# The last attention as one block: the transport plan scaled by twelve 128-row products of four masked columns per half step, for both tiles, and divided on the output

### Which function is being tuned?

```python
def _sot(q):
    N = q.shape[-2]
    qn = q / (jnp.linalg.norm(q, axis=-1, keepdims=True) + 1e-08)
    C = 1.0 - jnp.einsum('bhnd,bhmd->bhnm', qn, qn)
    eye = jnp.eye(N, dtype=bool)
    C = jnp.where(eye, DIAG_VAL, C)
    log_K = -C / OT_REG
    log_marg = -jnp.log(jnp.float32(N))
    log_v = jnp.zeros(q.shape[:2] + (N,), dtype=q.dtype)
    for _ in range(SINKHORN_ITERS):
        log_u = log_marg - jax.nn.logsumexp(log_K + log_v[..., None, :], axis=-1)
        log_v = log_marg - jax.nn.logsumexp(log_K + log_u[..., :, None], axis=-2)
    log_T = log_u[..., :, None] + log_K + log_v[..., None, :]
    z = jnp.exp(log_T)
    z = z / jnp.max(z, axis=(-2, -1), keepdims=True)
    z = jnp.where(eye, 1.0, z)
    return z
...
attn = _sot(q)
attn = jax.nn.softmax(attn * scale, axis=-1)
out = jnp.einsum('bhnm,bhmd->bhnd', attn, v)
out = out.transpose(0, 2, 1, 3).reshape(B, N, C)
out = jnp.einsum('bnc,oc->bno', out, w_proj) + b_proj
```

### What was edited?

The four blocks become one, and both tiles go the same way through it, interleaved. In a half step each tile has twelve products, one for a head: the weights are the head's kernel matrix for all 128 rows (four sequences of 32), the moving side is the scale spread over four columns and masked so that column b holds only sequence b's rows. The result of head h lies in rows 32 (h mod 4), so the sums come out in another layout ("by heads") than they went in; odd half steps take a turned copy of the kernel matrix in that layout, made once by three transposes a tile. The first half step is a product with the mask itself. VectorE makes a reciprocal and a multiplication by the mask for each tile and half step. After the last half step the plan is weighed, divided by its largest entry and exponentiated; the softmax's sum is a 17th column of ones in the values and divides the output. The diagonal is a product with (exp(0.25) - 1) times the identity. Scores are taken as 48 products of 32x32 blocks and go through the exponential straight from PSUM. Values and output are no longer padded; the output bias is a row of the projection.

The diff's core, with the new block's functions (k.arrived waits for the weights; link waits for the instruction itself):

```diff
-def scale_kernel(k, mem, K, Z, eye):
...
-            for n in range(STEPS):
-                src, _ = ends(n)
-                pe.wait_ge(scaled.sem, scaled.after(n + 1))
-                for h in range(HEADS):
-                    for b in range(P // 32):
-                        rows = slice(32 * b, 32 * b + 32)
-                        last = pe.matmul(ps[rows, 0, h:h + 1], K[rows, 0, h, :], src[rows, h:h + 1], start=True, stop=True)
-                last.then_inc(sums_in.sem, 1)
...
-            def second_tile(n):
-
-                src, dst = ends(n)
-                along_rows(spread[:, own, :], src[:, own])
-                link(dve.tensor_tensor(product[:, :, :], K[:, 1, :, :], spread[:, own, :], ALU.mult))
-                link(dve.tensor_reduce(dst[:, own], product[:, :, :], AX.X, ALU.add))
-                link(dve.reciprocal(dst[:, own], dst[:, own]))
...
+        first_bank = lambda t: 0 if t else 4
+        sums = lambda t: ps[:, 4 + t, 256:256 + HEADS]
+        outputs = lambda t: ps[:, t, 0:HEADS * 17].rearrange("p (h d) -> p h d", d=17)
+        wide = lambda x: x.unsqueeze(2).broadcast_to([P, HEADS, 32])
+                def scores(t):
+                    pe.wait_ge(qt_ready.sem, qt_ready.after(t + 1))
+                    for g in range(G):
+                        for b in range(B):
+                            own = slice(g * P + 32 * b, g * P + 32 * b + 32)
+                            for j in range(J):
+                                rows, col = slice(32 * j, 32 * j + 32), 32 * g
+                                last = pe.matmul(ps[32 * b:32 * b + 32, first_bank(t) + j, col:col + 32], QT[rows, t, own], QT[rows, t, own], start=True, stop=True)
+                    last.then_inc(scores_in.sem, 1)
+
+                def turn_kernel(t):
+                    for g in range(G):
+                        last = pe.transpose(ps[:, 6 + t, g * P:(g + 1) * P], K[:, t, J * g:J * g + J, :].rearrange("p h m -> p (h m)"), k.ident[:, :])
+                    last.then_inc(kernel_turned.sem, 1)
+
+                def scale(n, t):
+                    if n == 0:
+                        pe.wait_ge(kernel_ready.sem, kernel_ready.after(t + 1))
+                    else:
+                        pe.wait_ge(scaled[t].sem, scaled[t].after(n))
+                    if n == 1:
+                        pe.wait_ge(kt_ready.sem, kt_ready.after(t + 1))
+                    weight = KT if n % 2 else K
+                    for g in range(G):
+                        for x in range(4):
+                            h = 4 * g + x
+                            last = pe.matmul(ps[32 * x:32 * x + 32, 4 + t, 256 + 4 * g:256 + 4 * g + 4], weight[:, t, h, :],
+                                             U[:, t, h, :] if n else strips[:, :], start=True, stop=True)
+                    last.then_inc(sums_in[t].sem, 1)
+
+                def spread(t):
+                    pe.wait_ge(plain_ready.sem, plain_ready.after(t + 1))
+                    for g in range(G):
+                        last = pe.matmul(ps[:, 6 + t, g * P:(g + 1) * P], wide_v[:, t, 4 * g:4 * g + 4, :].rearrange("p b m -> p (b m)"),
+                                         k.ident[:, :], start=True, stop=True)
+                    last.then_inc(spread_in.sem, 1)
+
+                def attend(t):
+                    pe.matmul(ps[:, t, 0:17 * HEADS], diagonal[:, :], V[:, t, :, :].rearrange("p h d -> p (h d)"), start=True, stop=False)
+                    pe.wait_ge(shares_ready.sem, shares_ready.after(t + 1))
+                    for h in range(HEADS):
+                        for b in range(B):
+                            own = slice(32 * b, 32 * b + 32)
+                            last = pe.matmul(ps[own, t, 17 * h:17 * h + 17], Z[own, t, h, :], V[own, t, h, :], start=False, stop=(h == HEADS - 1))
+                    last.then_inc(o_in.sem, 1)
+
+                def turn_out(t):
+                    pe.wait_ge(o_ready.sem, o_ready.after(t + 1))
+                    flat = O[:, t, :, :].rearrange("p h d -> p (h d)")
+                    for c in range(NC):
+                        last = pe.transpose(ps[0:C, 2 + t, c * P:(c + 1) * P], flat[:, c * C:(c + 1) * C], k.ident[:, :])
+                    last.then_inc(o_turned.sem, 1)
+
+                def project(t):
+                    pe.wait_ge(ot_ready.sem, ot_ready.after(t + 1))
+                    for c in range(NC):
+                        last = pe.matmul(ps[:, 6 + t, 0:D], OT[:, t, c, :], w["wo"][:, c, :], start=(c == 0), stop=(c == NC - 1))
+                    last.then_inc(out_in.sem, 1)
+
+...
+                k.arrived(pe, "a3")
+                pe.wait_ge(ones_ready.sem, ones_ready.after(1))
+                queries(0)
+                queries(1)
+                values(0)
+                values(1)
+                turn_q(0)
+                scores(0)
+                turn_q(1)
+                pe.wait_ge(v_ready.sem, v_ready.after(OWN))
+                scores(1)
+                for n in range(STEPS):
+                    for t in range(OWN):
+                        scale(n, t)
+                        if n == STEPS - 1:
+                            spread(t)
+                        if n == 0:
+                            if t == 0:
+                                pe.wait_ge(loaded.sem, loaded.after(32))
+                            turn_kernel(t)
+                pe.wait_ge(fixed_ready.sem, fixed_ready.after(1))
+                attend(0)
+                attend(1)
+                turn_out(0)
+                project(0)
+                turn_out(1)
+                project(1)
+...
+                def kernels(t):
+                    act.wait_ge(scores_in.sem, scores_in.after(t + 1))
+                    act.activation(K[:, t, :, :].rearrange("p (g j) m -> p j g m", j=J),
+                                   ps[:, first_bank(t):first_bank(t) + J, 0:32 * G].rearrange("p j (g m) -> p j g m", g=G),
+                                   ACT.Exp, bias=ten[:, :], scale=10.0).then_inc(exped.sem, 1)
+
+                def spread_kernel(t):
+                    act.wait_ge(kernel_turned.sem, kernel_turned.after(t + 1))
+                    act.copy(KT[:, t, :, :].rearrange("p h m -> p (h m)"), ps[:, 6 + t, 0:HW]).then_inc(kt_ready.sem, 1)
+
+                def shares(t):
+                    act.wait_ge(z_ready.sem, z_ready.after(t + 1))
+                    act.activation(Z[:, t, :, :], Z[:, t, :, :], ACT.Exp, scale=0.25).then_inc(shares_ready.sem, 1)
+
+...
+                def squares(t):
+                    dve.wait_ge(squared.sem, squared.after(t + 1))
+                    link(dve.tensor_reduce(length[:, t, :], SQ[:, t, :, :], AX.X, ALU.add))
+                    dve.tensor_scalar(length[:, t, :], length[:, t, :], 1e-36, None, ALU.max).then_inc(limited.sem, 1)
+
+                def normalise(t):
+                    x = length[:, t, :]
+                    dve.wait_ge(length_ready.sem, length_ready.after(t + 1))
+                    link(dve.tensor_scalar(x, x, 1e-8, None, ALU.add))
+                    link(dve.reciprocal(x, x))
+                    dve.tensor_tensor(QN[:, t, :, 0:16], ps[:, 2 + t, 0:HW].rearrange("p (h d) -> p h d", d=HP)[:, :, 0:16],
+                                      x.unsqueeze(2).broadcast_to([P, HEADS, 16]), ALU.mult).then_inc(qn_ready.sem, 1)
+
+                def mask(t):
+                    dve.wait_ge(exped.sem, exped.after(t + 1))
+                    dve.tensor_tensor(K[:, t, :, :], K[:, t, :, :], off[:, :].unsqueeze(1).broadcast_to([P, HEADS, 32]), ALU.mult).then_inc(kernel_ready.sem, 1)
+
+                def scale(n, t):
+                    dve.wait_ge(sums_in[t].sem, sums_in[t].after(n + 1))
+                    x = plain[:, t, :]
+                    link(dve.reciprocal(x, sums(t)))
+                    dve.tensor_tensor(U[:, t, :, :], x.unsqueeze(2).broadcast_to([P, HEADS, B]), strips[:, :].unsqueeze(1).broadcast_to([P, HEADS, B]),
+                                      ALU.mult).then_inc(scaled[t].sem, 1)
+                    if n == STEPS - 2:
+                        dve.tensor_copy(wide_v[:, t, :, :], wide(x)).then_inc(plain_ready.sem, 1)
+
+                def weigh(t):
+                    z = Z[:, t, :, :]
+                    dve.wait_ge(spread_in.sem, spread_in.after(t + 1))
+                    link(dve.tensor_tensor(z, K[:, t, :, :], ps[:, 6 + t, 0:HW].rearrange("p (h m) -> p h m", m=32), ALU.mult))
+
+                def peaks(t):
+                    z = Z[:, t, :, :]
+                    dve.wait_ge(sums_in[t].sem, sums_in[t].after(STEPS))
+                    link(dve.reciprocal(share[:, t, :], sums(t)))
+                    link(dve.tensor_tensor(z, z, wide(share[:, t, :]), ALU.mult))
+                    link(dve.tensor_reduce(top[:, t, 0:HEADS], z, AX.X, ALU.max))
+                    link(dve.transpose(top_t[:, t, :], top[:, t, :]))
+                    link(dve.tensor_reduce(peak[:, t:t + 1], top_t[:, t, :], AX.X, ALU.max))
```

(191 more changed lines are left out.)

203 lines of the change are left out of this document (36 added, 167 removed).

### What did one profiled run look like?

How to read it: one execution, slowest core, us unless ns; L and a number is a source line. 1 busy time by engine, 2 the same in 40 slices (tenths; PEclk the granted TensorE clock), 3 DMA queues, 4 the chain that set the end, 5 groups by cost and what they waited for, 6 DMA issues and landing times. The chain is left out here.

```text
span 1107.6 us, 25299 instructions; the slowest of 8 cores (1096.7 to 1107.6 us)
## 1 busy us (share of the span) xinstructions
PE 867.3 (78%) x10060; PEld 728.3 (66%) x10060; DVE 647.6 (58%) x1794; ACT 459.2 (41%) x1232; POOL 299.4 (27%) x328
## 2 busy tenths in 40 slices
PE   5578979469993779877878899978696888946458
PEld 2346758469993567656656899967464888935337
DVE  3657965523432778645655498867656842138753
ACT  2436762124441357725653544423158842230021
POOL 1334442032204956410001144421401760000000
PEclk9679998569997899989977899998688898965559
DMA  6350002631212560000000000000020004000000
GB/s 151 83 162 20 4 3 77 229 52 51 51 28 54 150 226 4 3 1 1 1 1 0 1 2 1 2 1 1 1 114 1 1 1 171 1 2 5 4 1 8
DMA packets 23381, 46.17 MB, mean 42 GB/s; under 512 B 10702, under 2 KB 18176, under 8 KB 22464
## 3 DMA queue, kind: packets, MB, share of 16 engines
q1 hardware_dynamic: 21392, 39.96, 11.4%
q0 software_dynamic: 1872, 4.59, 2.2%
HBM read 39.20 MB, written 5.34 MB: 40 GB/s over the span
## 5 line engine op out<-in xcount | busy, mean ns | idle before, releaser
L682 ACT ACTIVATE f_hidden<-psum,f_slot_w 128x128 f32<-128x128 f32 x138 | 38.2, 375 | 36.1 <-PE psum L641 36.1
L652 PE MATMUL psum<-f_slot_w,f_hidden 128*128 128x192 f32 x276 | 51.0, 335 | 0.7 <-issue 0.7
L609 POOL DMA_INDIRECT f_x_sorted<-normed_x,f_holder x23 | 24.9, 1084 | 81.6 <-PE psum L628 52.6
L708 DVE TENSOR_TENSOR f_y<-psum,f0b_w 128x192 f32<-128x192 f32 x23 | 8.2, 358 | 65.7 <-PE psum L652 65.7
L652 PEld LDWEIGHTS psum<-f_slot_w,f_hidden 128*128 128x128 f32 x276 | 44.2, 190 | 3.6 <-issue 0.9
L371 PE MATMUL psum<-f_xt,f_w 128*128 128x256 f32 x168 | 42.8, 405 | 0.5 <-PEq L1145 0.5
L879 DVE BATCH_NORM_STATS2 bn_stats<-residual 128x6 f32<-128x192 f32 x100 | 35.7, 358 | 12.4 <-POOL residual L1244 9.6
L1494 PE MATMUL psum<-f_xt,f_wqk 128*128 128x128 f32 (+1 forms) x256 | 37.0, 295 | 4.0 <-DVE f_probs_blocks L1622 4.0
L1885 POOL TENSOR_TENSOR a_ku<-a_kernel,a_u_scale 128x768 f32<-128x768 f32 x1 | 1.5, 1478 | 135.2 <-DVE a_top L1861 135.2
L3000 PE MATMUL psum<-a_w,a_weighed_t 128*128 128x192 f32 x160 | 31.9, 351 | 7.6 <-ACT a_weighed_t L3054 7.5
L371 PEld LDWEIGHTS psum<-f_xt,f_w 128*128 128x128 f32 x168 | 34.1, 206 | 5.3 <-issue 0.6
(11 more groups left out here) (527 smaller groups left out, 2517.1 us busy)
## 6 DMA issues: line engine op xcount, KB each, us to landing
f0b_w<-in_f0b_w SPq DMA_DIRECT2D x1, 5376.0 KB, 17.6
f0a_w<-in_f0a_w SPq DMA_DIRECT2D x1, 4632.0 KB, 18.5
f_w<-in_f_w SPq DMA_DIRECT2D x1, 4096.0 KB, 17.0
tok_x<-in_tok_x SPq DMA_DIRECT2D x4, 896.0 KB, 14.0
f2late_w<-in_f2late_w SPq DMA_DIRECT2D x1, 3072.0 KB, 10.0
routed_y<-f_y SPq DMA_DIRECT2D x23, 96.0 KB, 1.6
normed_x<-f_xn SPq DMA_DIRECT2D x16, 96.0 KB, 1.8
f_w<-in_f_w SPq DMA_DIRECT2D x1, 1280.0 KB, 7.3
```

The lines of the kernel that those rows point to most:

```text
L609: pool.indirect_dma_start(out=XS[:, s % XRING, :], out_offset=None, in_=dram["normed_x"], in_offset=bass.IndirectOffsetOnAxis(ap=holder[:, ...
L652: last = pe.matmul(ps[:, Y_BANK, 0:D], hid[:, s % 2, f * P:(f + 1) * P], w2s[:, s % RING, f, :], start=(f == 0), stop=(f == NF - 1))
L682: act.activation(hid[:, s % 2, f * P:(f + 1) * P], ps[:, HIDDEN_BANK + f, 0:P], ACT.Gelu, bias=own1[:, s % RING, SLOT_W1 - NF + f:SLOT_W1 ...
```

### How fast was the old version?

| | |
|---|---|
| time, median of 3 runs (range) | 1110.62 us (1109.29 to 1141.07) |
| the profiled execution's own time | 1109.65 us |
| its span on the slowest core (core 6) | 1107.6 us |
| spans of the eight cores | 1096.7 to 1107.6 us |
| busy: PE, PEld, DVE, ACT, POOL | 867.3, 728.3, 647.6, 459.2, 299.4 us |
| instructions | 25299, of them 10060 matrix products |

### What was predicted before the run?

The prediction took the last attention, 97.8 us without overlap, as on the path to the end, its new loop bound by TensorE. Gains of 7 us (loop), 10 (before) and 10 (behind) sum to 27, giving 1083 us, range 1068 to 1099.

### Did it help?

| | before | after |
|---|---|---|
| time, median | 1109.95 us | 1068.93 us |
| spans of the eight cores | 1096.7 to 1107.6 us | 1052.3 to 1068.0 us |
| matrix products among the instructions | 10060 | 9502 |

The account below looks back on a forecast made before the run.

Parts of the forecast that it names:

- The loop before: The core of the last attention: 19 half steps of 2.6 us, with VectorE the busier engine at 15.54 of 20 us.
- the unexplained waits: In the old loop, TensorE waiting for nothing visible, 18.1 us in 20 places; an undisturbed pair of half steps takes 4.47.
- The loop after: Twenty half steps, 1.9 us each bound by TensorE plus waits, kernel matrix turned once (1 us): 43 us against 50, 7 gained.
- VectorE's steps: In the new loop, reciprocal and multiplication at 0.23 us each, for two tiles about 1.0 us with the steps between.
- The waits after: In the new loop, instructions halve (96 instead of 192 a half step), so unexplained waits were put at half, 0.2 us.
- The ends: Stretch before the loop from 23.0 to 13 us, stretch behind it from 24.7 to 15 us, 10 us gained at each.
- The way to the other side: 128-row products not overlapping, 1.5 us a tile: loop 65 us; all but 5 us of the ends' gain eaten, kernel 1121 us.
- The sum: Whole kernel 27 us less, 1083 us; chances: faster by over 2% 0.71, within 2% 0.26, slower by over 2% 0.03.

### Why was the prediction right in direction and short in size?

The main cause: the scaling loop was bound by the supply of TensorE's instructions, and the change removes nearly half of them while it takes the second tile off VectorE (1824 products in the loop before, 982 after). The loop fell from 50.2 to 30.2 us, nearly half of the attention's 42 us; the rest is the two ends, 11 us each. What shows it:

- With 48 small products for each of both tiles the loop took 107.8 us and the kernel 1146.65 us, with a pause of 1.6 us or more after every 128 products and their weight loads. Over 30 instruction packets of 16 KB that is 3.6 us each. The kernel before has 14 in 50.2 us, the same 3.6; the kernel after has 8 in 30.2, 3.8.
- The kernel before shows the same pauses: nine, 8.5 us in all, with 128 products and 3.5 to 4.0 us from one restart to the next (in two places twice that). The pause is not a fixed price of a block: it is 1.6 to 2.1 us where the 128 products run in 1.9 us, and 0.4 to 0.9 us in the kernel after, where they wait for scales in between. What sets the interval stays open. The packets themselves take 1.8% of 16 engines, by estimate 1.0 us each (0.018 x 16 x 50.2 / 14).
- With one tile in the loop it took 25.2 us. Twelve unread products a half step brought it back to 29.8 us; one wide unread product, which keeps TensorE busy for longer (25.2 us of the loop against 21.4), left it at 25.2.
- With the twelve products for the first tile and the second tile left on VectorE the loop took 50.0 us, at VectorE's pace of 2.44 us a half step, and the kernel 1088.54 us. With the old products and the second tile on VectorE both put back into the new block it took 57.8 us. So from there fewer instructions alone gain 7.8 us, taking the second tile off VectorE alone costs 50.0 us, and both together gain 27.6.

The section "ISA Cache" of the Trainium skill's page "Advanced Engine Details and Errata" says that a cache line of instructions is 16 KB, 256 instructions. The traces agree: packets of 16 KB, and pauses after 128 products with 128 weight loads.

Point by point:

- The loop before: the prediction took VectorE for the limit (2.2 us a half step) and the unexplained waits for an addition. VectorE, at 2.2 us, was a close second. At 3.6 us for 128 pairs, the 96 pairs of a half step need 2.7 us, and 2.6 were measured. The "18.1 us in 20 places" of waiting was moreover read as time of TensorE as a whole, but it counts idle time before products and before weight loads both; before products alone it is 8.5 us in 9 places. With 48 products for both tiles the same figure is 107.2 us in a window of 107.8 where TensorE's products were busy for 57.4, and the idle time there is 50.4.
- The loop after, the step that failed: the prediction put a tile's twelve products at 0.95 us, hence 1.9 us a half step, bound by TensorE's time for the products, and 43 us in all. Measured: 0.50 us for a tile, 1.10 us for an undisturbed half step, 30.2 us in all. The half steps were put 16 us too high (20 x 0.8). Against that, turning the kernel matrix and spreading the last scale took about 3 us where 1 was forecast (25.2 us with one tile in the loop, less 20 x 1.10), and the pauses 5 us where 4 were. The loop thus accounts for 13 of the 15 us by which the attention's gain was forecast too small (27 forecast, 42 measured; each end gave one more). The price was taken from 24 weight loads of 128x32 in front of 128 moving columns; with four columns a pair follows the next after 13.3 ns ((0.50 - 0.194) / 23, where 0.194 is the length of one), the same as for the old 32x32 blocks with one column ((1.46 - 0.187) / 95 = 13.4). And the limit named was the wrong one: without the second tile the half step stayed at 1.10 us, the length of one tile's chain. With both tiles the loop after is still paced by the supply of instructions: 128 products every 3.5 to 3.75 us are up to 1.4 us for the 48 of a half step (3.75 x 48 / 128).
- VectorE's steps: 0.23 us each was forecast for reciprocal and multiplication; 0.23 and 0.21 were measured.
- The waits after: half the instructions, half the waits, 0.2 us a half step, was forecast. 5.0 us over 20 half steps, 0.25 each, was measured. The number came out by luck, as the reason had not been worked out: it is the number of instructions against the rate of their supply.
- The ends: 13 and 15 us were forecast for the stretches before and behind the loop, 12.0 and 13.7 measured. With the old loop put back into the new block they were 11.7 and 14.3 us and the kernel kept a ratio of 0.9829, so this gain does not hang on the loop. No run takes the parts of the ends one by one. Behind the loop, clearing (2.62 us), turning (2.32 us for each of two tiles) and normalising (1.34 us each) the probabilities took VectorE 9.9 us in the kernel before and are gone, which fits the 11.0 us gained there; that they are its cause is argued, not shown.
- The way to the other side, in which products of 128 rows do not overlap and cost 1.5 us for a tile, did not come: they take a third of that.
- The sum: 1083 us was forecast, 1068.93 measured, inside the range of 1068 to 1099 by less than 1 us. The direction and the sizes of the two ends were right; the loop's gain was 20 us where 7 were forecast.

### What carries over to other kernels?

Where TensorE runs many tiny products, count instructions beside busy time: pauses marked "issue" that recur after the same number of products (128 here) are a supply limit, and fewer, larger products shorten them even if they do redundant arithmetic, as the masked columns do here. A loop with several near limits (VectorE 2.2 us a half step, instructions 2.7) has to lose all of them in one change; in the new block, either change alone gave a loop of 50 us or more (50.0 and 107.8). Take the price of a product from a row with the same number of moving columns.

### What did the runs show of the hardware that was not expected?

- At the clock of 0.50 a product and its weight load followed the next after 13.3 ns with 128x32 weights and four columns, and after 13.4 ns with 32x32 weights and one column: four times the weights for the same issue time.
- TensorE's instructions arrived at 16 KB per 3.6 us in the loop that used them fastest, 28 ns for a pair, twice its execution interval. In loops that needed fewer, the interval between packets grew (5 packets in 25.2 us and 5 in 50.0 us) and the pauses went.
- A 0.74 us product fitted into the 0.6 us gap of a chain without moving the chain's period of 1.10 us, since its tail overlapped the next products' start.
